# A graph-attention layer on one core: two single last tiles, and one-hots made by ScalarE

### What is the reference?

```python
# x: 8192 x 256 f32, adj: 8192 x 8192 int32 (0 or 1, about 4 ones a row), H = 4 heads of D = 64
h = jnp.maximum(_layernorm(x, axis=-1), 0.0)
support = (h @ weight).reshape(-1, H, D).transpose(1, 0, 2)
f1 = jnp.einsum('hnd,hd->hn', support, weight_u[..., 0])[:, None, :]
f2 = jnp.einsum('hnd,hd->hn', support, weight_v[..., 0])[:, :, None]
masked = jax.nn.leaky_relu(f1 + f2, 0.2) * adj
attn = softmax_over(masked != 0)            # per row and head
out = einsum('hnm,hmd->hnd', attn, support) + bias + h @ proj_w.T + proj_b
return x + out
```

### Which lines change?

The last single tiles are two and not four, so there are 33 groups and 35 steps. Steps 28 and 29 pick two tiles each; step 30 (`LATE`) picks tiles 62 and 63, each split and listed right behind its pick, 62 at the step's start and 63 at its end. Steps from 30 on have an order of their own on TensorE, VectorE and ScalarE. In all steps `onehot` and `onehotT` are made by ScalarE instead of VectorE: a square of the distance, and rectifiers that turn it into 0 or 1. `onehot` has three buffers instead of two.

```diff
-ALONE = 4
+ALONE = 2
...
-    counts = [2, 1] * (G // 2 - 2) + [1] * (ALONE - 1)
+    LATE = G - ALONE - 1
+    counts = [2, 1] * (LATE // 2 - 1) + [2, 2] + [ALONE] + [0] * (ALONE + 2)
...
# TensorE
+            for g in range(LATE, G + 2):
+                if g == LATE:
                     offsets(g)
                     aggregate(g - 2, 0)
                 if g < G:
                     edge_records(g)
+                if LATE < g < G:
+                    for b in range(groups[g - 2][1]):
+                        aggregate(g - 2, b)
+                if LATE < g < G - 1:
+                    offsets(g + 1)
+                if g <= G:
                     row_scores(g - 1)
+                if g == LATE:
+                    aggregate(g - 2, 1)
+                if g <= G:
                     edge_refs(g - 1)
+                if g >= G:
+                    aggregate(g - 2, 0)
+                if g == LATE:
+                    offsets(g + 1)
+                    pack_tile(TILES - 1)
...
# ScalarE
-            def distances(g):
+            def one_hot(g):
...
+                for b in range(size):
+                    n = step(nc.scalar.activation(distance[:, b], edge_odd[:], ACT.Square, bias=mid[:, b:b + 1]))
+                for b in range(size):
+                    after(n - size + 1 + b)
+                    step(nc.scalar.activation(distance[:, b], distance[:, b], ACT.Relu, bias=minus_reach[:, b:b + 1]))
+                for b in range(size):
+                    after(n + 1 + b)
+                    last = nc.scalar.activation(onehot[:, g % RING, b], distance[:, b], ACT.Relu, scale=-1.0,
+                                                bias=ones_f[:, 0:1])
+                last.then_inc(s_onehot, 1)
...
+            def one_hot_turned(g):
...
+                    n = step(nc.scalar.activation(row_off[:, b], row_no[:], ACT.Square, scale=-1.0,
+                                                  bias=edge_rec[:, g % 2, b, E_ROW:E_ROW + 1]))
...
+                    last = nc.scalar.activation(onehotT[:, g % RING, b], row_off[:, b], ACT.Relu, scale=-1.0,
+                                                bias=ones_f[:, 0:1])
...
# VectorE
-            def one_hot(g):
-                    last = v.tensor_scalar(onehot[:, g % 2, b], distance[:, b], reach[:, b:b + 1], None, ALU.is_lt)
...
-                    v.tensor_scalar(onehotT[:, g % RING, b], row_no[:], rec[:, b, E_ROW:E_ROW + 1], None, ALU.is_equal)
...
+            for g in range(LATE, G + 2):
+                if g == LATE:
+                    picked = split_words(TILES - 2, 1, pick_words(TILES - 2, 0))
+                    list_own(g + 1)
+                if g <= G:
                     scores(g - 1)
                 if g < G:
                     list_spill(g)
+                if g <= G:
                     row_maximum(g - 1)
+                for b in range(groups[g - 2][1]):
+                    output(g - 2, b)
+                if g <= G:
                     shift(g - 1)
                     weigh(g - 1)
+                if g == LATE:
+                    picked = split_words(TILES - 1, 1, pick_words(TILES - 1, 0))
+                    list_own(g + 2)
```

More of the change, by code:

```diff
@@ L63, in gat_kernel @@
     G = len(groups)
-    counts = [2, 1] * (G // 2 - 2) + [1] * (ALONE - 1)
-    counts += [0] * (G + 2 - len(counts))
-    assert sum(counts) == TILES - FIRST
+    LATE = G - ALONE - 1
+    counts = [2, 1] * (LATE // 2 - 1) + [2, 2] + [ALONE] + [0] * (ALONE + 2)
+    assert sum(counts) == TILES - FIRST and len(counts) == G + 2 and LATE % 2 == 0
     picks = [list(range(FIRST + sum(counts[:g]), FIRST + sum(counts[:g + 1]))) for g in range(G + 2)]
-    for g in range(1, G):
+    for g in range(1, LATE + 1):
         assert FIRST + sum(counts[:g]) >= groups[g][0] + groups[g][1]
@@ L154, in gat_kernel @@
         reach = sb("reach", [P, GS])
+        minus_reach = sb("minus_reach", [P, GS])
         distance = sb("distance", [P, GS, P])
-        onehot = sb("onehot", [P, 2, GS, P])
+        row_off = sb("row_off", [P, GS, P])
+        onehot = sb("onehot", [P, RING, GS, P])
         onehotT = sb("onehotT", [P, RING, GS, P])
@@ L223, in gat_kernel @@
         s_filed = sem("offsets_recorded")
-        s_distance = sem("distance_ready")
         s_slot_pen = sem("slot_penalty_ready")
         s_onehot = sem("onehot_ready")
+        s_onehotT = sem("onehotT_ready")
         s_rec = sem("edge_records_ready")
@@ L417, in edge_records @@
                 for b in range(size):
-                    mm = nc.tensor.matmul(ps_rec[:, b], onehot[:, g % 2, b], record[:, first + b, OWN:R_F1],
+                    mm = nc.tensor.matmul(ps_rec[:, b], onehot[:, g % RING, b], record[:, first + b, OWN:R_F1],
                                           start=True, stop=True)
@@ L423, in row_scores @@
                 pe.wait_ge(s_score, g + 1)
+                pe.wait_ge(s_onehotT, g + 1)
                 for b in range(groups[g][1]):
@@ L431, in edge_refs @@
                 for b in range(groups[g][1]):
-                    mm = nc.tensor.matmul(ps_ref[:, b], onehot[:, g % 2, b], row_ref[:, b], start=True, stop=True)
+                    mm = nc.tensor.matmul(ps_ref[:, b], onehot[:, g % RING, b], row_ref[:, b], start=True, stop=True)
                 mm.then_inc(s_refe, 1)
@@ L445, in _, with pack_tile @@
             pe.wait_ge(s_staged, TILES)
-            for g in range(G + 2):
-                new = [t + 1 for t in picks[g] if t + 1 < TILES]
-                if g < G:
-                    offsets(g)
[L450 to L454, removed]
+            def pack_tile(t):
+                pack_places(t)
+                for u in range(UNITS):
+                    pack_unit(t, u)
+            for g in range(LATE):
+                new = [t + 1 for t in picks[g]]
+                offsets(g)
+                pack_places(new[0])
+                for u in range(UNITS // 2):
+                    pack_unit(new[0], u)
+                if g >= 2:
+                    aggregate(g - 2, 0)
+                edge_records(g)
+                if g > 0:
+                    row_scores(g - 1)
+                for u in range(UNITS // 2, UNITS):
+                    pack_unit(new[0], u)
+                if g > 0:
+                    edge_refs(g - 1)
+                if g >= 2:
+                    aggregate(g - 2, 1)
+                for t in new[1:]:
+                    pack_tile(t)
+            for g in range(LATE, G + 2):
+                if g == LATE:
+                    offsets(g)
                     aggregate(g - 2, 0)
@@ L457, in _ @@
                     edge_records(g)
-                if 0 < g <= G:
+                if LATE < g < G:
[4 more added lines that the diff above has]
+                if g <= G:
                     row_scores(g - 1)
[L460 to L463, removed]
+                if g == LATE:
+                    aggregate(g - 2, 1)
+                if g <= G:
                     edge_refs(g - 1)
[L465 to L471, removed]
+                if g >= G:
+                    aggregate(g - 2, 0)
+                if g == LATE:
+                    offsets(g + 1)
+                    pack_tile(TILES - 1)
                 if g == G + 1:
@@ L544, in clear, with after @@
                                      ACT.Copy, scale=0.0, bias=NEG).then_inc(s_cleared, 1)
-            def distances(g):
+            def after(n):
+                act.wait_ge(s_act, n)
+            def one_hot(g):
                 first, size = groups[g]
                 act.wait_ge(s_spilled, g + 1)
-                if g > 0:
-                    act.wait_ge(s_onehot, g)
-                nc.scalar.activation(reach[:, 0:size], spilled[:, first:first + size], ACT.Square, scale=0.5)
+                n = step(nc.scalar.activation(reach[:, 0:size], spilled[:, first:first + size], ACT.Square))
                 nc.scalar.activation(slot_pen[:, g % RING, 0:size], held[:, 0:size], ACT.Copy, scale=-NEG,
                                      bias=NEG).then_inc(s_slot_pen, 1)
+                after(n)
+                step(nc.scalar.activation(minus_reach[:, 0:size], reach[:, 0:size], ACT.Copy, scale=-1.0))
                 act.wait_ge(s_offset, g + 1)
-                n = step(nc.scalar.activation(mid[:, 0:size], ps_list[:, GS:GS + size], ACT.Copy))
+                n = step(nc.scalar.activation(mid[:, 0:size], ps_list[:, GS:GS + size], ACT.Copy, scale=2.0))
                 nc.scalar.activation(record[:, first:first + size, R_OFF], ps_list[:, 0:size],
                                      ACT.Copy).then_inc(s_filed, 1)
-                act.wait_ge(s_act, n)
+                if g >= RING:
+                    act.wait_ge(s_refe, g - RING + 1)
+                after(n)
                 for b in range(size):
-                    last = nc.scalar.activation(distance[:, b], edge_odd[:], ACT.Square, scale=0.5,
-                                                bias=mid[:, b:b + 1])
-                last.then_inc(s_distance, 1)
```

(69 more changed lines are left out.)

### What does the profiler show before the change?

The page is one execution under the profiler, slowest core; times in us unless marked ns, Lnnn a source line. Parts: engine busy times, 40 slices in busy tenths (PEclk is TensorE's granted clock), DMA queues, the critical chain, the costliest instruction groups (busy, mean ns, idle before and its releaser), DMA issues.

```text
span 914.1 us, 11345 instructions
## 1 busy us (share of the span) xinstructions
PE 730.2 (80%) x3015; PEld 441.9 (48%) x3015; DVE 650.9 (71%) x2785; ACT 128.6 (14%) x478; POOL 531.6 (58%) x602
## 2 busy tenths in 40 slices
PE   2979999999567878787877888787877888777854
PEld 0656666666324435454543545344443545445533
DVE  4557566666258886786879678696978779697774
ACT  0223332223110100000110000010100001110010
POOL 4434555455377765766566676666666666676350
PEclk9989999999869878788898879797887889788776
DMA  9999999999999999999999999999999999999220
GB/s 299 406 396 389 401 406 409 406 404 409 367 366 392 396 398 390 365 384 387 373 388 385 398 365 390 394 362 397 329 399 382 379 385 389 397 369 397 102 61 21
DMA packets 115393, 329.84 MB, mean 361 GB/s; under 512 B 13472, under 2 KB 40274, under 8 KB 115328
## 3 DMA queue, kind: packets, MB, share of 16 engines
q1 hardware_dynamic: 79232, 277.89, 78.6%
q0 software_dynamic: 18432, 34.30, 10.9%
q10 hardware_dynamic: 17664, 16.91, 5.3%
HBM read 328.99 MB, written 16.91 MB: 378 GB/s over the span
## 4 chain that ended last, share of the span: by engine, by line
DMA 33%; PE 31%; DVE 28%; issue 3%; POOL 3%; ACT 2%; POOLq 0%; SPq 0%; DVEq 0%; ACTq 0%
DMA adj_raw<-in_adj 23%; PE ps_agg L441 8%; PE ps_words L380 8%; DMA att<-in_x 8%; DVE att L881 6%; PE ps_two L380 5%; PE ps_two L361 3%; PE ps_agg L361 3%; DVE cand L737 3%; DVE out_tile L893 3%; PE ps_score L425 2%; DMA att<-support_table,idx 1%; DVE stats L771 1%; DMA support_table<-att 1%; DVE onehotT L825 1%
## 5 line engine op out<-in xcount | busy, mean ns | idle before, releaser
L666 POOL DMA_INDIRECT att<-support_table,idx x384 | 417.4, 1087 | 238.7 <-issue 104.1
L380 PE MATMUL ps_words<-adj_raw,pack_w 128*128 128x512 fp8e4 x640 | 190.7, 436 | 35.7 <-DMA adj_raw<-in_adj 35.7
L441 PE MATMUL ps_agg<-att,ident 128*128 128x260 f32 x640 | 182.6, 440 | 15.2 <-DVE att L881 15.2
L441 PEld LDWEIGHTS ps_agg<-att,ident 128*128 128x128 f32 x640 | 139.3, 224 | 50.6 <-issue 26.1
L380 PE MATMUL ps_two<-adj_raw,pack_w 128*128 128x512 fp8e4 x384 | 122.2, 467 | 30.1 <-DMA adj_raw<-in_adj 30.1
L380 PEld LDWEIGHTS ps_words<-adj_raw,pack_w 128*128 128x128 bf16 x640 | 63.2, 108 | 138.7 <-DMA adj_raw<-in_adj 50.8
L881 DVE TENSOR_TENSOR att<-att 128x1536 f32<-128x1536 f32 x64 | 109.5, 1750 | 0.6 <-ACT att L575 0.6
L737 DVE MAX8 cand<-ps_words 128x8 f32<-128x128 f32 x320 | 67.1, 281 | 38.5 <-PE ps_words L380 38.5
L380 PEld LDWEIGHTS ps_two<-adj_raw,pack_w 128*128 128x128 bf16 x384 | 39.5, 115 | 99.0 <-DMA adj_raw<-in_adj 44.7
L657 POOL COPY record<-att 128x8 f32<-128x8 f32 x64 | 13.7, 214 | 120.3 <-ACT att L517 120.3
L815 DVE TENSOR_SCALAR edge_slot<-edge_rec,edge_at 128x2 f32<-128x2 f32 (+1 forms) x34 | 8.3, 244 | 85.9 <-ACT edge_rec L569 85.9
(11 more groups left out here) (126 smaller groups left out, 832.5 us busy)
## 6 DMA issues: line engine op xcount, KB each, us to landing
adj_raw<-in_adj SPq DMA_DIRECT2D x256, 1024.0 KB, 15.2
support_table<-att ACTq DMA_DIRECT2D x16, 520.0 KB, 10.8
att<-in_x SPq DMA_DIRECT2D x16, 512.0 KB, 7.9
out<-out_tile ACTq DMA_DIRECT2D x64, 128.0 KB, 6.5
att<-support_table,idx POOLq DMA_INDIRECT x384
w_all<-in_proj_wT SPq DMA_DIRECT2D x2, 128.0 KB, 5.9
w_all<-in_weight SPq DMA_DIRECT2D x2, 128.0 KB, 6.3
uv_row<-in_weight_u SPq DMA_DIRECT2D x1, 128.0 KB, 3.8
```

What stands on the lines that cost most here:

```text
L380: mm = nc.tensor.matmul(ps_words[buffer_of(t)][:, k * 512:(k + 1) * 512], pack_w[:, u * UT + s, :], adj_low[:, n % HELD, s, k * 512:(k + 1 ...
L441: mm = nc.tensor.matmul(ps_agg[:, b, 0:ROW], ident[:] if k < OWN else onehotT[:, g % RING, b], gathered[:, g % RING, b, k], start=(k == 0) ...
L666: pool.indirect_dma_start(gathered[:, g % RING, b, k, :], None, table, bass.IndirectOffsetOnAxis(idx[:, g % RING, b, k:k + 1], 0), bounds_ ...
```

### What were the times without the change?

| what | us |
|---|---|
| median of 3 runs | 918.21 (915.63 to 918.34) |
| profiled execution, own time | 915.82 |
| its span | 914.1 |
| PE busy | 730.2 (80%) |
| VectorE (DVE) busy | 650.9 (71%) |
| ScalarE (ACT) busy | 128.6 (14%) |
| GpSimd (POOL) busy | 531.6 (58%) |
| DMA, mean rate over the span | 361 GB/s |

### What was predicted before the run?

Loads were taken to bound the kernel up to about 840 us, with no gain there. Behind them, an end near 909.5 instead of 911.5 and about a microsecond from the one-hots summed to -3 us: 915.2 us, range 908.5 to 920.

### Faster or slower?

Run time stayed within half a per cent, down by 0.42%.

The changed kernel takes 913.92 us (median of 15 runs, 912.38 to 915.65), the kernel before 917.98 us in 15 runs (915.63 to 921.0). The ratio is 0.9958 with a 95% interval of 0.9946 to 0.9969: 4.06 us faster. The profiled execution took 913.36 us, its span 911.6.

The account below looks back on a forecast made before the run.

Parts of the forecast that it names:

- the regrouping of the last tiles: Tail behind the loads: tile 63 listed some 16 us sooner, 43 to 44 us behind it; end near 909.5, not 911.5.
- the one-hots off VectorE's late chain: Late steps behind the loads: one-hots moved off VectorE give about a microsecond more.
- I expect nothing from that stage: Load-bound stage up to about 840 us: taking the one-hots off VectorE gains nothing, as VectorE isn't the limit there.
- the DMA share: From 700 to 800 us: 1.02 at 389 GB/s, taken as a sign that loads bound the kernel.
- The forecast's danger: Steps 29 and 30 run longer, tile 63 listed only at 872, end at 915.5, about 922 us; slower had 0.16.

### Why was the prediction right in time and wrong in its main reason?

The prediction said 915.2 us and faster; 913.92 was measured, and the direction and the range held. It took 2 us of its gain from the regrouping of the last tiles, 1 us from the one-hots off VectorE's late chain, and nothing from the steps that the loads pace. The runs give another account: the regrouping gains nothing, and the one-hots gain more than was forecast for them. That the sum came within 1.3 us is luck.

**The main cause is VectorE's time for the one-hots.** With ScalarE making the one-hots and nothing else of the change, the kernel took 913.07 us against 917.34 (ratio 0.9955, 0.9938 to 0.9972), which is the whole gain. With the regrouping, the late order and the third `onehot` buffer kept and the one-hots back on VectorE it took 917.14 (ratio 0.9998), no gain. With the same passes on VectorE made twice it took 921.59 us against 917.68 (ratio 1.0035, 1.0017 to 1.0053). VectorE's busy time is 623.7 us with ScalarE's one-hots alone, 650.9 before and 676.7 with the passes doubled, so each 26 to 27 us of work cost about 4 us of the end.

That TensorE waited for the one-hot behind VectorE's pick is not it: with the one-hot ahead of the pick the time stayed (ratio 1.0005, 0.9989 to 1.0021), since TensorE then waited for the row scores behind the same pick, 19.0 us where both waits had been 20.4. From 430 to 797 us these two waits come to as much in the other traces too, 19.0 us with ScalarE's one-hots alone (no releaser is named for it) and 20.0 with VectorE's time doubled:

```profile
PE ps_score L428 <- issue: 19.0, 9, 2.1
```

What differs in that stretch is TensorE's wait for the listing of the next group, which VectorE does late in each step. The three lines are those of the kernel before, of ScalarE's one-hots alone and of VectorE's time doubled:

```profile
PE ps_list L409 <- DVE spilled L800: 3.8, 9, 0.4
PE ps_list L411 <- DVE spilled L828: 3.8, 9, 0.4
PE ps_list L410 <- DVE spilled L801: 26.6, 12, 4.5
```

In all four traces with ScalarE's one-hots in these steps it is 3.4 to 3.9 us, and in four others with VectorE's 11.0 to 18.2, but before's own trace has 3.8. So a listing that comes later is a way by which VectorE's time reaches TensorE in some traces; that it carries the 4.3 us is not shown.

**The one-hots were a mis-sized term: about a microsecond was forecast for them, 4.3 us were measured.** For the late steps alone the microsecond is borne out: with ScalarE's one-hots for the last six groups only the kernel took 916.66 us against 918.15 (ratio 0.9985, 0.9970 to 0.9999), 1.5 us less. The rest is missing in the forecast, which put the other steps at nothing. A late step shows how little work of VectorE carries how much. First TensorE in step 31 of the kernel before (timeline: start, length, line, what, idle before):

```profile
860.80 0.40 PE L418 MATMUL ps_list<-record,onehot 128*128 128x17 f32 x2 [1.45 <-DVE onehot L807]
862.04 0.66 PE L425 MATMUL ps_score<-score_slot,onehotT 128*128 128x44 f32 x2 [0.85 <-DVE score_slot L847]
862.49 3.62 PE L380 MATMUL ps_two<-adj_raw,pack_w 128*128 128x512 fp8e4 x8
866.19 3.50 PE L441 MATMUL ps_agg<-att,ident 128*128 128x260 f32 x10
```

and the same step with ScalarE's one-hots alone:

```profile
857.22 0.29 PE L420 MATMUL ps_list<-record,onehot 128*128 128x17 f32 x2
859.72 0.42 PE L428 MATMUL ps_score<-score_slot,onehotT 128*128 128x44 f32 x2 [2.21 <-issue]
859.97 1.98 PE L382 MATMUL ps_two<-adj_raw,pack_w 128*128 128x512 fp8e4 x8
861.92 2.44 PE L444 MATMUL ps_agg<-att,ident 128*128 128x260 f32 x10
```

The same eight products of the pack take 3.62 us in the one and 1.98 in the other, the ten of the sum 3.50 and 2.44. The granted clock (the column behind POOL's, where 1.00 is the upper of TensorE's two levels, 2.4 GHz, and 0.50 the lower, 1.2 GHz) differs; before:

```profile
860.00:865.00 5.00, 3.35 (x10) 1.62 (x11) 4.53 (x27) 0.19 (x1) 2.18 (x3) 0.65 0.10 28
```

and with ScalarE's one-hots alone:

```profile
860.00:865.00 5.00, 4.80 (x25) 3.16 (x24) 4.55 (x26) 0.39 (x2) 1.00 (x1) 1.00 0.06 17
```

From the listing ahead of this step to the one at its end (852.30 to 868.75 before, 851.09 to 864.77 after) the step shrank from 16.5 to 13.7 us; 2.7 us is what these two groups of products took longer at the lower clock (0.65, and 0.67 from 865 to 870 us), 1.64 and 1.06 us. Before's trace is the long end, though: three others with VectorE's one-hots in this step took 14.8 to 15.0 us at a granted clock of 0.88 or 0.89 over the step, and the one with ScalarE's for the last six groups alone 13.7 at 1.00. Their eight products of the pack, first with VectorE's time doubled, then with ScalarE's one-hots for the last six groups:

```profile
870.75 3.25 PE L381 MATMUL ps_two<-adj_raw,pack_w 128*128 128x512 fp8e4 x8
863.56 1.98 PE L385 MATMUL ps_two<-adj_raw,pack_w 128*128 128x512 fp8e4 x8
```

So 1.1 to 1.3 us of the difference comes again in other executions. Nor is all of it kept: with ScalarE's one-hots alone the next sum takes 3.96 us (at 867.92), where before's takes 2.43 (at 873.24), and the last sums run slow in both kernels (4.67 us for ten products at 891.23 with ScalarE's one-hots, 4.36 at 895.15 before). That VectorE's time sets how TensorE's clock falls was not tested by itself.

**"I expect nothing from that stage" is not borne out, nor refuted for good.** With ScalarE's one-hots for groups 0 to 27 alone the kernel took 917.08 us against 918.15 (ratio 0.9990, 0.9974 to 1.0005), for the last six groups alone 916.66 (0.9985, 0.9970 to 0.9999). Four traces with ScalarE's one-hots in the load-paced steps, the changed kernel's among them, take 495.8 to 496.0 us from group 3 to group 28, five with VectorE's 497.3 to 502.0, but the doubled time only 499.2. Counted from the span's start, the four reach group 28 at 797.5 to 798.9 us and the five at 801.0 to 804.6, all but before's own, which is there at 797.6. TensorE's waits for loads from 430 to 797 us fall from 41.8 us before to 13.0 with VectorE's time doubled, so there the loads set the pace less. How the 4.3 us split between the two stages stays open.

What misled was the DMA share. With it just above 1 the rate still differs, here in the kernel before in a stretch of the first stage and over most of the second (columns as in the rows above, the last two the DMA share and GB/s):

```profile
137.00:160.00 23.00, 22.38 (x106) 15.36 (x105) 14.53 (x61) 6.85 (x16) 11.54 (x21) 1.00 1.04 409
430.00:820.00 390.00, 313.89 (x1281) 181.97 (x1279) 310.01 (x1328) 37.92 (x200) 251.87 (x233) 0.85 1.01 381
```

The Trainium skill says as much of the share in "Perfetto Trace Analysis", section "Identifying the Most-Contended Engine": since there are 16 DMA engines, occupancy misleads, and HBM utilization is to be read instead. The trace agrees with the 381 to 409 GB/s above. And SyncE's own waits from 430 to 820 us in that kernel show that loads were issued as TensorE let go of their buffers:

```profile
SPq L309 <- PE ps_words L380: 177.3, 60, 8.5
SPq L309 <- PE ps_two L380: 169.0, 58, 8.4
```

That is 346 of 390 us; the traces of the changed kernel and of ScalarE's one-hots alone show 217 and 236. So a load's issue hangs on TensorE, whose order also holds products that wait for VectorE, and a full DMA share is no proof that VectorE's work is free. In the kernel before VectorE was busy 71% of the span, and moving work off it paid nevertheless. The Trainium skill says in "Perfetto Trace Analysis", section "Optimizing Scalar/DVE Operations", that moving work to ScalarE may make sense where VectorE is saturated.

**The regrouping went as forecast in shape, and nets nothing.** The last listing was forecast 16 us sooner with 43 to 44 us behind it; the traces have 13.6 us sooner and 40.2 behind, 2.5 us net: two misses of about 3 us that nearly cancel. But the kernel with the regrouping and one-hots on VectorE took 917.14 us against 917.34 (ratio 0.9998, 0.9981 to 1.0016), and with ScalarE's one-hots the regrouping went with a ratio of 0.9958 instead of 0.9955. So the forecast's 2 us for it measured nothing, and the 2.5 us of the two traces mustn't be put down to it: the trace of the regrouped kernel with VectorE's one-hots, too, is 3.4 us shorter behind group 28 than before, but reached it 7 us later, and its runs as a whole are no shorter. Two single tiles in the old order cost 5.4 us (922.76 against 917.34); the late order, which lists tile 62 at 857.34 instead of 871.12, only earns that back. The forecast's danger, a last listing only at 872 and an end at 915.5, is near what the trace of the regrouped kernel with VectorE's one-hots shows, 874.9 and 915.3; but that kernel was 7.0 us behind the changed one already at group 28 (804.6 against 797.6).

### What carries over to other kernels?

A part of a change that looks like a side matter can be the whole of it: run the parts alone before you credit the large one. A full DMA share doesn't tell that transfers ran at full rate (here 381 to 409 GB/s at shares of 1.01 to 1.04); ask what each load's issue waits for before calling another engine's work free. And where an engine waits for two results of the same engine in a row, taking the first wait away can only lengthen the second (20.4 us became 19.0 here); time the whole kernel with the other engine's work taken away and with it doubled before you credit a wait.

### What did the runs show of the hardware that was not expected?

A trade of 83 us of ScalarE's work (128.6 to 211.7 us busy) for 29 us of VectorE's (650.9 to 621.6) made the kernel faster. Identical groups of products on TensorE, in the same step some 10 to 13 us behind the end of the heavy loads, differed by a factor of up to 1.8: eight of 128x512 took 1.98 us in both traces with ScalarE's one-hots there, at a granted clock of 1.00 over the step, and 3.18 to 3.62 us in four with VectorE's, at 0.79 to 0.89. Ahead of them TensorE had waited 2.21 us in the first two, and in the four 1.45 and 0.85 to 0.92 us, or 2.56 us in one piece.
